# Routed sum with first norm on VectorE: factor and residual in two fused operations, and one step less in the chain

## What was changed

The first norm loses its pass on ScalarE: VectorE forms (y - mean) * ln_g in one operation, then times the factor plus the residual in a second, each over 128x256. The addition of eps (`c_ve`) and the sign (`c_nm`) are VectorE operations; POOL keeps the power and, for the second norm alone, the product `c_nb`. The low halves are POOL's, but for the last two steps. `x2` of a step is made in the same turn of the loop as its sum, so `c_h` follows one turn earlier. SyncE issues the load of the residual ahead of that of the routed rows, and the residual has `ln_b` added one turn earlier.

```diff
@@ -1529,14 +1531,16 @@
     y_d = sig("c_y_d", G2)
     bn = [sig(f"c_bn{k}", G2) for k in range(2)]
     mvs = [sig(f"c_mv{k}", G2) for k in range(2)]
-    rsd = [sig(f"c_rs{k}", 4) for k in range(2)]
-    z_d = sig("c_z_d", G2)
-    zg_d = sig("c_zg", 1)
+    ve_d = [sig(f"c_ve{k}", 1) for k in range(2)]
+    nm_d = sig("c_nm", 1)
+    rs_d = [sig(f"c_rs{k}", 1) for k in range(2)]
+    nb_d = sig("c_nb", 1)
+    zg_d = sig("c_zg", G2)
     xb_d = sig("c_xb_d", 1)
-    x2_d = sig("c_x2", 1)
+    x2_d = sig("c_x2", G2)
     h_d = sig("c_h", G2)
     hh_d = sig("c_hh", 1)
-    hl_d = sig("c_hl", 1)
+    hl_d = g["hl_done"] = sig("c_hl", 1)
     wrap_d = sig("c_wrap")
...
         def residual(i, b):
-            wait(sp, x2_d, x2_d.at(i, -1), True)
+            wait(sp, x2_d, x2_d.at(i - 1, 0), True)
...
+            if exists(i - 1, count):
+                residual(i - 1, 1 - b)
             if exists(i + 1, count):
                 routed(i + 1, 1 - b)
-            if exists(i - 1, count):
-                residual(i - 1, 1 - b)
...
-        def rstd(k, i):
-
-            wait(pool, mvs[k], mvs[k].at(i, G2), True)
-            wait(pool, (z_d, h_d)[k], (z_d, h_d)[k].at(i, 0), True)
-            pool.tensor_scalar(ve[k][:, :], mv[k][:, :, 1], EPS, None, ALU.add).then_inc(rsd[k].sem, 1)
-            pool.tensor_scalar(nb[k][:, :], mv[k][:, :, 0], -1.0, None, ALU.mult).then_inc(rsd[k].sem, 1)
-            wait(pool, rsd[k], rsd[k].at(i, 2), True)
-            pool.tensor_tensor(out=rs[k][:, :], in0=ve[k][:, :], in1=mhalf[:, :], op=ALU.pow).then_inc(rsd[k].sem, 1)
-            wait(pool, rsd[k], rsd[k].at(i, 3), True)
-            pool.tensor_tensor(out=nb[k][:, :], in0=nb[k][:, :], in1=rs[k][:, :], op=ALU.mult).then_inc(rsd[k].sem, 1)
+        def rstd(k, n, read):
+            wait(pool, ve_d[k], ve_d[k].at(n, 1), True)
+            wait(pool, read, read.at(n, 0), True)
+            pool.tensor_tensor(out=rs[k][:, :], in0=ve[k][:, :], in1=mhalf[:, :], op=ALU.pow).then_inc(rs_d[k].sem, 1)
+
+        def low(n, b):
+            wait(pool, hh_d, hh_d.at(n, 1), True)
+            pool.tensor_tensor(out=h3l[:, slot(n)], in0=h3[:, b], in1=h3h[:, slot(n)], op=ALU.subtract).then_inc(hl_d.sem, 1)
 
         def body(i, b):
+            if exists(i - 2, count):
+                rstd(0, i - 2, x2_d)
             if exists(i - 1, count):
                 n, c = i - 1, 1 - b
                 wait(pool, yk_ld[c], yk_ld[c].at(n // 2, 16), True)
                 wait(pool, y_d, y_d.at(n - 1, 0), True)
                 pool.tensor_tensor(out=v[:, c], in0=yk[:, c, :, 0], in1=yk[:, c, :, 1], op=ALU.add).then_inc(v_d.sem, 1)
+            if exists(i - 3, count - LAST):
+                low(i - 3, 1 - b)
             if exists(i - 2, count):
-                rstd(0, i - 2)
-                wait(pool, x_ld[b], x_ld[b].at(i // 2, 0), True)
-                pool.tensor_tensor(out=xin[:, b], in0=xin[:, b], in1=lnb.unsqueeze(1).to_broadcast([P, G2, D]), op=ALU.add).then_inc(xb_d.sem, 1)
-            if exists(i - 3, count):
-                rstd(1, i - 3)
+                rstd(1, i - 2, h_d)
+                wait(pool, nm_d, nm_d.at(i - 2, 1), True)
+                wait(pool, rs_d[1], rs_d[1].at(i - 2, 1), True)
+                pool.tensor_tensor(out=nb[:, :], in0=nm[:, :], in1=rs[1][:, :], op=ALU.mult).then_inc(nb_d.sem, 1)
+            if exists(i - 1, count):
+                n, c = i - 1, 1 - b
+                wait(pool, x_ld[c], x_ld[c].at(n // 2, 16), True)
+                pool.tensor_tensor(out=xin[:, c], in0=xin[:, c], in1=lnb.unsqueeze(1).to_broadcast([P, G2, D]), op=ALU.add).then_inc(xb_d.sem, 1)
...
-            if exists(i - 4, count):
-                wait(act, rsd[1], rsd[1].at(i - 4, 4))
-                wait(act, hl_d, hl_d.at(i - 5, 0))
+            if exists(i - 3, count):
+                n, c = i - 3, 1 - b
+                wait(act, nb_d, nb_d.at(n, 1))
+                wait(act, hl_d, hl_d.at(n - 1, 0))
                 for t in range(G2):
-                    act.activation(h3[:, b, t], x2[:, pair(i - 4) + t], ACT.Identity, bias=nb[1][:, t:t + 1], scale=rs[1][:, t:t + 1]).then_inc(h_d.sem, 1)
-                wait(act, h_d, h_d.at(i - 4, G2))
-                act.activation(h3h[:, slot(i - 4)].rearrange("p t n -> p (t n)"), h3[:, b].rearrange("p t n -> p (t n)"), ACT.Copy).then_inc(hh_d.sem, 1)
+                    act.activation(h3[:, c, t], x2[:, pair(n) + t], ACT.Identity, bias=nb[:, t:t + 1], scale=rs[1][:, t:t + 1]).then_inc(h_d.sem, 1)
+                wait(act, h_d, h_d.at(n, G2))
+                act.activation(h3h[:, slot(n)].rearrange("p t n -> p (t n)"), h3[:, c].rearrange("p t n -> p (t n)"), ACT.Copy).then_inc(hh_d.sem, 1)
...
-            if exists(i - 2, count):
-                wait(act, rsd[0], rsd[0].at(i - 2, 4))
-                wait(act, x2_d, x2_d.at(i - 3, 0))
-                for t in range(G2):
-                    act.activation(z[:, b, t], ysum[:, b, t], ACT.Identity, bias=nb[0][:, t:t + 1], scale=rs[0][:, t:t + 1]).then_inc(z_d.sem, 1)
...
-        def stats(k, i, x):
-            wait(dve, mvs[k], mvs[k].at(i, 0), True)
+        def stats(k, n, x, read):
+            wait(dve, mvs[k], mvs[k].at(n, 0), True)
             for t in range(G2):
                 dve.bn_stats(st[k][:, t], x(t)).then_inc(bn[k].sem, 1)
-            wait(dve, rsd[k], rsd[k].at(i, 0), True)
+            wait(dve, read, read.at(n, 0), True)
             for t in range(G2):
-                wait(dve, bn[k], bn[k].at(i, t + 1), True)
+                wait(dve, bn[k], bn[k].at(n, t + 1), True)
                 dve.bn_aggr(mv[k][:, t], st[k][:, t]).then_inc(mvs[k].sem, 1)
+            wait(dve, mvs[k], mvs[k].at(n, G2), True)
+            wait(dve, rs_d[k], rs_d[k].at(n, 0), True)
+            dve.tensor_scalar(ve[k][:, :], mv[k][:, :, 1], EPS, None, ALU.add).then_inc(ve_d[k].sem, 1)
...
             if exists(i - 2, count):
-                wait(dve, y_ps, y_ps.at(i - 2, 1))
-                wait(dve, z_d, z_d.at(i - 3, 0))
-                wait(dve, v_d, v_d.at(i - 2, 1))
+                n = i - 2
+                wait(dve, y_ps, y_ps.at(n, 1))
+                wait(dve, v_d, v_d.at(n, 1))
                 for t in range(G2):
                     dve.scalar_tensor_tensor(ysum[:, b, t], bank_y[b][t][:, 0:D], sgs[:, 0:1], v[:, b, t], ALU.mult, ALU.add).then_inc(y_d.sem, 1)
-                wait(dve, y_d, y_d.at(i - 2, G2))
-                stats(0, i - 2, lambda t: ysum[:, b, t])
+                wait(dve, y_d, y_d.at(n, G2))
+                stats(0, n, lambda t: ysum[:, b, t], zg_d)
...
-            if exists(i - 3, count):
+            if exists(i - 2, count):
+                n = i - 2
+                for t in range(G2):
+                    dve.scalar_tensor_tensor(z[:, b, t], ysum[:, b, t], mv[0][:, t, 0:1], lng[:, :], ALU.subtract, ALU.mult).then_inc(zg_d.sem, 1)
+                wait(dve, xb_d, xb_d.at(n, 1))
+                wait(dve, rs_d[0], rs_d[0].at(n, 1))
+                for t in range(G2):
+                    wait(dve, zg_d, zg_d.at(n, t + 1))
+                    dve.scalar_tensor_tensor(x2[:, pair(n) + t], z[:, b, t], rs[0][:, t:t + 1], xin[:, b, t], ALU.mult, ALU.add).then_inc(x2_d.sem, 1)
+                wait(dve, x2_d, x2_d.at(n, G2), True)
+                stats(1, n, lambda t: x2[:, pair(n) + t], nm_d)
+                wait(dve, nb_d, nb_d.at(n, 0), True)
+                dve.tensor_scalar(nm[:, :], mv[1][:, :, 0], -1.0, None, ALU.mult).then_inc(nm_d.sem, 1)
+            if i - 3 >= count - LAST and exists(i - 3, count):
                 n, c = i - 3, 1 - b
-                wait(dve, z_d, z_d.at(n, G2))
-                dve.tensor_tensor(z[:, c], z[:, c], lng.unsqueeze(1).to_broadcast([P, G2, D]), ALU.mult).then_inc(zg_d.sem, 1)
-                wait(dve, xb_d, xb_d.at(n, 1))
-                wait(dve, zg_d, zg_d.at(n, 1))
-                dve.tensor_tensor(x2[:, pair(n):pair(n) + G2], z[:, c], xin[:, c], ALU.add).then_inc(x2_d.sem, 1)
-                wait(dve, x2_d, x2_d.at(n, 1), True)
-                stats(1, n, lambda t: x2[:, pair(n) + t])
-            if exists(i - 4, count):
-                wait(dve, hh_d, hh_d.at(i - 4, 1))
-                dve.tensor_tensor(h3l[:, slot(i - 4)], h3[:, b], h3h[:, slot(i - 4)], ALU.subtract).then_inc(hl_d.sem, 1)
+                wait(dve, hh_d, hh_d.at(n, 1))
+                wait(dve, hl_d, hl_d.at(n, 0))
+                dve.tensor_tensor(h3l[:, slot(n)], h3[:, c], h3h[:, slot(n)], ALU.subtract).then_inc(hl_d.sem, 1)
...
     @block.tensor
     def _(pe):
@@ -1759,7 +1774,7 @@
 
         cleared(pe)
         wait(pe, e_w_lo, (E - 1) * NCK + NSC)
-        for i in range(-1, count + 5):
+        for i in range(-1, count + 2):
             body(i, i % 2)
```

More of the change, by code:

```diff
@@ L1488, in combine @@
     count = NG2
+    LAST = 2
     GR = G2 * P
@@ L1507, in combine @@
     ve = [mem(f"c_ve{k}", [P, G2]) for k in range(2)]
+    nm = mem("c_nm", [P, G2])
```

(7 more changed lines are left out.)

## The program it belongs to

```python
y = moe + shared                      # two routed experts of eight, and a shared one
mu = jnp.mean(y, axis=-1, keepdims=True)
var = jnp.var(y, axis=-1, keepdims=True)
ffn = (y - mu) * jax.lax.rsqrt(var + LN_EPS) * ln_g + ln_b
x = x + ffn                           # x2 in the kernel
h3 = _layernorm(x, axis=-1)           # input of the next block, a convolution
```

## The kernel as it stood

| what | before |
|---|---|
| median of three runs | 1091.29 us (1089.41 to 1092.44) |
| the profiled execution: its time, its span | 1091.89 us, 1090.1 us |
| mean granted TensorE clock | 0.898 |
| busy over the span: PE, DVE, ACT, POOL | 921.0, 702.9, 492.4, 547.9 us |
| chain that ended last, POOL's share | 10% |
| first and last VectorE sum `c_y` (L1694) | starts 836.93 and 950.84 us |
| one POOL addition of 128x512 f32 (L1627) in steady steps | 1306 ns |
| one VectorE addition x<-c_z,c_x of 128x512 f32 (L1708) | 692 ns |
| first column copy `v_hc` of the convolution | starts 966.66 us |

### Profiler output for the unedited kernel

One profiled execution on the slowest core, in us unless ns is written; L12 is line 12 of the kernel. 1 busy time (PEld: TensorE's weight loads), 2 busy tenths in 40 slices (PEclk: granted clock), 3 DMA queues, 4 the chain that ended last, 5 costly groups with the idle time before them and its releaser, 6 DMA issues. The chain is left out here.

```text
span 1090.1 us, 26818 instructions
## 1 busy us (share of the span) xinstructions
PE 921.0 (84%) x9160; PEld 707.8 (65%) x9160; DVE 702.9 (64%) x1802; ACT 492.4 (45%) x895; POOL 547.9 (50%) x662
## 2 busy tenths in 40 slices
PE   4899999999884399999999999999987998625555
PEld 2355556556553278888888888888875766425544
DVE  3465664464524569999997776665633899933267
ACT  2345454543431234344444434343424877655435
POOL 5043751551333858899888841121222999920034
PEclk9699996887965689999999999999997999968879
DMA  6564674474422811101112311111115774129913
GB/s 184 170 185 120 210 264 146 133 238 145 127 77 82 300 41 31 40 22 41 31 31 93 113 41 60 40 60 41 50 40 185 255 263 155 62 93 423 408 40 116
DMA packets 94667, 140.53 MB, mean 129 GB/s; under 512 B 9885, under 2 KB 76088, under 8 KB 90330
## 3 DMA queue, kind: packets, MB, share of 16 engines
q1 hardware_dynamic: 85602, 118.29, 33.1%
q0 software_dynamic: 6816, 18.75, 4.7%
q10 hardware_dynamic: 2136, 1.99, 0.6%
HBM read 98.12 MB, written 40.88 MB: 128 GB/s over the span
## 5 line engine op out<-in xcount | busy, mean ns | idle before, releaser
L1381 ACT ACTIVATE e_gel<-bank,e_gbt,e_gst 128x256 f32<-128x256 f32 x312 | 159.3, 561 | 75.8 <-PE bank L1346 75.8
L1344 PE MATMUL bank<-e_xh,ws 128*128 128x256 f16 x624 | 172.3, 276 | 0.0
L1345 PE MATMUL bank<-e_xl,ws 128*128 128x256 f16 x624 | 171.9, 276 | 0.0
L1346 PE MATMUL bank<-e_xh,ws 128*128 128x256 f16 x624 | 171.7, 275 | 0.0
L1358 PE MATMUL bank<-ws,e_gh 128*128 x624 | 170.1, 273 | 0.0
L1360 PE MATMUL bank<-ws,e_gl 128*128 x624 | 170.1, 273 | 0.0
L1359 PE MATMUL bank<-ws,e_gh 128*128 x624 | 170.1, 273 | 0.0
L1297 POOL DMA_INDIRECT yk_d<-e_yo,e_ix x78 | 81.7, 1048 | 173.1 <-DVE e_yo L1452 154.8
L578 POOL DMA_INDIRECT xs_d<-h,sc x64 | 63.4, 991 | 152.0 <-DVE sc L800 136.5
L628 ACT ACTIVATE p<-bank 77x512 f32<-77x512 f32 x128 | 75.3, 592 | 140.6 <-PE bank L1000 138.3
L1438 DVE TENSOR_TENSOR e_gl<-e_gel,e_gh 128x1024 f16<-128x1024 f32 x78 | 113.1, 1450 | 2.7
(11 more groups left out here) (234 smaller groups left out, 2062.4 us busy)
## 6 DMA issues: line engine op xcount, KB each, us to landing
toe<-toe_d SPq DMA_DIRECT2D x32, 1024.0 KB, 12.1
wf<-in_w SPq DMA_DIRECT2D x16, 1024.0 KB, 8.5
e_xr<-xs_d SPq DMA_DIRECT2D x39, 260.0 KB, 2.8
c_yk<-yk_d SPq DMA_DIRECT2D x16, 512.0 KB, 4.3
q<-qx_d SPq DMA_DIRECT2D x32, 192.0 KB
xa<-in_x SPq DMA_DIRECT2D x8, 512.0 KB, 4.3
qx_d<-qh SPq DMA_DIRECT2D x32, 128.0 KB
x<-in_x SPq DMA_DIRECT2D x8, 512.0 KB, 4.9
```

The costliest lines, as they stand in the source:

```text
L1344: pe.matmul(out, wh, xh[:, b, k], start=k == 0, stop=False)
L1345: pe.matmul(out, wh, xl[:, b, k], start=False, stop=False)
L1346: m = pe.matmul(out, wl, xh[:, b, k], start=False, stop=k == KD - 1)
L1381: act.activation(gel[:, f // 4, f % 4], bank_u[f // 2 % 2][:, (f % 2) * TR:(f % 2 + 1) * TR], ACT.Gelu, bias=gbt[:, b, f:f + 1], scale=gst ...
```

## Forecast, written ahead of the run

The prediction took POOL's turn to set the 8.0 us step, with VectorE close behind. Twelve steps winning 0.65 us each (8 us) plus 6 us from the drain made 14 us, giving 1077 us, between 1069 and 1086.

## Timing with the edit

Run time went up by 0.71%.

The kernel became slightly slower. Its median is 1097.72 us (1086.84 to 1105.28, 16 runs) against 1091.12 us before (1082.43 to 1101.06, 16 runs); the ratio is 1.0071, with a 95% interval of 1.005 to 1.0092. The profiled execution took 1097.31 us, its span 1095.5 us, at a mean granted clock of 0.896 (0.898 before).

A forecast was written before the change was run, and what follows sets the result against it.

The forecast's parts named there:

- POOL set the step before: Steady steps: POOL, busy 7.35 of 8.0 us, sets the step; it falls to some 5.7 us and stops being the limit.
- VectorE's waits on ScalarE's high half: Steady steps: these waits of VectorE would be mostly gone, helping a step take about 7.35 us instead of 8.0.
- The price of the four fused operations: VectorE, steady steps: four fused operations over 128x256 cost at most 0.47 us each by c_y's row, 1.9 together.
- The three tiny operations: VectorE, steady steps: three tiny operations gained by the change add perhaps 0.4 us.
- the forecast's 7.35: Length of a steady step after the change: about 7.35 us instead of 8.0, VectorE's busy time staying near 7.2.
- The steps: Routed sum and its norms: twelve steps win 0.65 us each, 8 us in all.
- The drain: From the last sum to the last low half: one turn instead of two, 15.7 us to about 9.5, a 6 us gain.
- The strongest way to the other side: VectorE the new limit, its fused operations stretched by POOL's longer ones: step 8.7 us, 1094 us; slower by over 0.3%: 0.04.

## Review

### Why the prediction was wrong

The forecast was 1077 us (1069 to 1086), faster; measured were 1097.72 us, 0.7% slower than before. The main cause of the outcome is that POOL's two long operations, the sum of the routed rows (`c_v`) and the low half, hold VectorE's fused operations until they are over, for about 1.9 us in a step. With both of POOL's operations cut from 256 to two columns a tile, and every other operation and the order kept, the kernel took 1067.35 us, and 26.6 us of the difference to the changed kernel lay between the first sum of the stage and the last.

- That POOL set the step before, and would no longer: right. POOL's share of the chain that ended last fell from 10% to 1%, VectorE's is 8%, and POOL now idles 2 us a step. Its busy time fell to 6.4 us a step (63.95 in 87 us), not to the 5.7 of the forecast, as its two powers, beside VectorE, took 1.20 us on the mean instead of 0.71.
- That VectorE's waits on ScalarE's high half would go: right. They were 0.57 us a step on the mean, and the steady steps show none.
- The price of the four fused operations, two called `c_z` and two `x`, put at "at most 0.47 each, 1.9 together" by the row of the sum `c_y`: this step failed. 0.47 us is what they take alone (470 ns in the changed kernel's drain, 474 and 478 with POOL's operations cut). In the steady steps the two pairs took 1.88 and 1.77 us, 3.65 together. In each pair one operation was held until POOL's operation was over: 1.48 and 1.38 us. The figure came from `c_y`, which reads one input from a matmul bank; `c_z` and `x` read two tensors from SBUF, and of the fused operations only those are held. In the kernel before, a pair of `c_y` takes 0.87 us with POOL's `c_v` running all through it, and the low half of the transposed rows (`c_xl`, a bank and a tensor) takes 0.67 us there, again inside `c_v`.
- The three tiny operations, "perhaps 0.4": right. Start to start they take 0.24, 0.08 and 0.07 us.
- The high half of the shared expert (`c_gl`) gave something back: 1.77 us before, 1.22 now, because POOL's residual addition no longer starts before it. The forecast had left it at 1.78. Without any holding of its fused pairs the step is 6.75 us, the mean with both of POOL's operations cut (101.2 us over 15 steps; VectorE and TensorE are both busy over 65 of 68 us there); the forecast's 7.35 was too much by 0.6 and lacked 1.9 of holding. The sum is 8.64.
- The steps: twelve of them were to win 0.65 us each, 8 us, and the other three of the stage were put at nothing. From the first sum to the last the stage grew by 13.9 us instead (113.9 to 127.8): 8.5 us in those twelve, 5.4 in the first two steps and the last. That is a miss of 22 us, as much as the whole error of 20.7 us and a little more.
- The drain, 15.7 us to about 9.5: right. It took 9.6 us. The start of the convolution moved with it: its first column copy came 0.54 us after the last low half.
- The strongest way to the other side was named in the prediction as POOL's longer operations stretching the fused ones, with a step of 8.7 us and 1094 us. The step came out at 8.64; the time lay above 1094 because the other three steps grew too. It put the low half above all, but `c_v` cost as much: with `c_v` alone cut the stage was 15.1 us shorter, with the low half alone 12.5. What was wrong was its weight: 0.04 for all outcomes slower by over 0.3%.

The rows of before told of it. These lines of the kernel before, in order of time, are from the start of the stage (835.78 to 842.86), from a steady one and from the drain (952.64):

```profile
835.78 1.23 DVE L1717 TENSOR_TENSOR c_gl<-c_gel,c_gh 128x1024 f16<-128x1024 f32 x1 [2.49 <-ACT c_gh L1661]
...
841.71 2.25 POOL L1623 TENSOR_TENSOR c_v<-c_yk 128x512 f32<-128x512 f32 x1
842.86 0.87 DVE L1694 SCALAR_TENSOR_TENSOR c_y<-bank,sgs,c_v 128x256 f32<-128x256 f32 x2
...
898.86 1.27 POOL L1623 TENSOR_TENSOR c_v<-c_yk 128x512 f32<-128x512 f32 x1
...
899.16 0.67 DVE L1700 TENSOR_TENSOR c_xl<-bank,c_xh 128x512 f16<-128x512 f32 x1
899.75 0.93 DVE L1705 TENSOR_TENSOR c_z<-c_z,c_lng 128x512 f32<-128x512 f32 x1
...
903.07 1.27 POOL L1627 TENSOR_TENSOR c_x<-c_x,c_lnb 128x512 f32<-128x512 f32 x1
...
903.64 1.77 DVE L1717 TENSOR_TENSOR c_gl<-c_gel,c_gh 128x1024 f16<-128x1024 f32 x1 [0.59 <-ACT c_gh L1661]
...
952.64 0.66 DVE L1705 TENSOR_TENSOR c_z<-c_z,c_lng 128x512 f32<-128x512 f32 x1
```

`c_y` and `c_xl`, which read a bank, are not held inside `c_v` (the `c_v` of 2.25 us was itself held by a `c_gl` that ended at 842.83, and ran on until 843.96). The multiplication takes 0.66 us with no long operation of POOL beside it and 0.93 when it starts inside `c_v`, and ends 0.55 us after `c_v`'s end (900.13). `c_gl` starts inside `c_x`, ends 1.07 us after its end (904.34), and takes 1.77 us instead of 1.23. Before, VectorE met a long operation of POOL late in its run and lost 0.27 and 0.55 us a step. The change put the power ahead of `c_v` and the low half behind it, so VectorE now meets both near their start, with its four fused operations, and they cost it about 1.0 and 0.9 us. What is left to do when POOL's operation ends goes with the columns: the held operations end 0.28 us after it over 256 columns, 0.55 over 512 and 1.07 to 1.08 over 1024 (`c_gl`), wherever at least 0.15 us of it was left when they started. So they do nearly all of their columns after it, which neither half speed nor any other fixed share would give.

The Trainium skill states this rule, in "SBUF — State Buffer", section "SBUF: two separate sides": VectorE and GpSimd share one pair of ports, as "an exclusive lock, not a bandwidth split", held for the whole instruction, and a VectorE operation with two SBUF inputs asks for it. The trace agrees: the held operations ended 0.28, 0.55 or 1.08 us after POOL's, by their columns, whatever was left of it when they started. The same section says that such a VectorE operation is held only by a GpSimd operation that reads SBUF; no run here has a long one that does not.

That one step less in the chain, or the wait for the power, made the steps longer is not borne out: with both of POOL's operations cut, the shorter chain and the power in front stayed, and most steps took 6.6 to 6.9 us.

### What to carry to other kernels

Before work is moved between VectorE and GpSimd, lay both engines' operations side by side in time: a VectorE operation with two SBUF tensors that starts inside a long GpSimd operation costs what is left of that one on top of its own time, less 0.1 to 0.2 us here. Take the price of such an operation from a row with the same kinds of operands, and the price of meeting the other engine from the difference between rows alone and together (0.66 and 0.93 us here, with 0.38 us of the other left), which stood in the profile of before. Offloading a 0.69 us operation to GpSimd as one of 1.34 us cost more than it freed here: with that one operation put back on VectorE, the step fell from 8.64 to 8.20 us.

### What the runs showed of the hardware that was not expected

- A VectorE operation over 128x256 with two SBUF inputs, 0.47 us alone, took up to 1.60 us in the changed kernel beside GpSimd, more than a slowdown to half speed would give. That longest one (871.94) started 0.04 us before GpSimd's operation (871.98) and was held all the same.
- In the two steps ahead of the last, where VectorE no longer has a transposed tile to split, it waited for the power and so started its two `x` operations together with GpSimd's pair of long ones; that pair took 2.72 and 2.73 us instead of 0.87.
- Tiny GpSimd operations are hit as hard: the power over 128x2 took 0.71 us alone and 1.68 when it started 0.1 us after VectorE's `c_gl` of 1.22 us.
- One input from SBUF was enough for two other kinds of VectorE operation. The addition of eps over 128x2 (`c_ve`), 0.17 us alone, took 0.48 in the changed kernel's drain when it started inside GpSimd's residual addition, and ended with it (965.67 and 965.64). With the low halves back on VectorE, a copy of 128x1024 fp16, 0.42 us alone, took 1.49 when it started inside a residual addition of GpSimd (876.27 to 877.72), and ended 0.28 us after it:

```profile
876.51 1.49 DVE L1694 COPY h3l<-h3l 128x1024 f16<-128x1024 f16 x1
```
